# A one-column write, waited for, between groups of four indirect row transfers on GpSimd

**Profiler page.** One profiled execution on the slowest core, in us unless ns is written; L12 is line 12 of the kernel. 1 busy time (PEld: TensorE's weight loads), 2 busy tenths in 40 slices (PEclk: granted clock), 3 DMA queues, 4 the chain that ended last, 5 costly groups with the idle time before them and its releaser, 6 DMA issues.

```text
span 142.8 us, 2058 instructions
## 1 busy us (share of the span) xinstructions
PE 110.5 (77%) x684; PEld 88.3 (62%) x684; DVE 93.6 (66%) x207; ACT 86.9 (61%) x197; POOL 85.2 (60%) x102
## 2 busy tenths in 40 slices
PE   5984999599995999999998979979999999000000
PEld 5974996256434866486697968959889799000000
DVE  5279616998999960106515639999992769943590
ACT  3039952144374948975799998739679496703550
POOL 8059780003787877778778777898787777800000
PEclk9999999999999999999999999999999999965555
DMA  3799769997111112112112111111111111128997
GB/s 105 226 300 381 294 270 405 329 393 317 37 51 46 55 37 57 57 40 52 42 54 55 37 55 40 38 37 37 37 55 60 55 39 57 55 78 282 333 303 198
DMA packets 14346, 19.27 MB, mean 135 GB/s; under 512 B 1664, under 2 KB 10112, under 8 KB 14336
## 3 DMA queue, kind: packets, MB, share of 16 engines
q1 hardware_dynamic: 9888, 13.63, 28.0%
q0 software_dynamic: 2048, 4.20, 10.1%
q10 hardware_dynamic: 2400, 1.32, 3.2%
HBM read 10.76 MB, written 8.39 MB: 134 GB/s over the span
## 4 chain that ended last, share of the span: by engine, by line
PE 34%; DVE 20%; DMA 12%; ACT 12%; POOL 9%; issue 8%; SPq 1%; POOLq 1%; DVEq 0%; ACTq 0%
PE bank L429 7%; POOL xn_tok L351 6%; DVE xnT L871 6%; PE bank L497 5%; PE bank L387 5%; DMA x_tok<-in_x 4%; DMA dec<-y_rows 4%; PE bank L484 4%; PE bank L486 3%; PE bank L485 3%; DVE inp L867 3%; ACT sq L633 3%; PE bank L397 2%; DVE xg_lo L847 2%; PE bank L418 2%
## 5 line engine op out<-in xcount | busy, mean ns | idle before, releaser
L351 POOL DMA_INDIRECT xn_tok<-xn_rows,idx_in x32 | 37.7, 1178 | 23.1 <-DVE idx_out L803 13.6
L358 POOL DMA_INDIRECT y_rows<-xn_tok,idx_out x32 | 33.5, 1047 | 10.1 <-issue 9.1
L497 PE MATMUL bank<-w_raw,h_sb 128*128 128x128 f32 x256 | 29.9, 275 | 0.0
L497 PEld LDWEIGHTS bank<-w_raw,h_sb 128*128 128x128 f32 x256 | 29.2, 192 | 0.0
L620 ACT ACTIVATE h_sb<-bank 128x512 f32<-128x512 f32 x32 | 19.0, 597 | 11.5 <-PE bank L486 9.5
L484 PE MATMUL bank<-xg_hi,w_hi 128*128 128x512 f32 x32 | 14.0, 438 | 4.6 <-DVE xg_lo L847 4.6
L429 PE MATMUL bank<-xc,par 128*128 128x512 f32 x32 | 15.3, 602 | 0.2 <-ACT dec L593 0.2
L847 DVE TENSOR_TENSOR xg_lo<-bank,xg_hi 128x512 fp32r<-128x512 f32 x8 | 5.5, 688 | 12.8 <-ACT xg_hi L614 12.8
L813 DVE TENSOR_TENSOR w_lo<-w_raw,w_hi 128x512 fp32r<-128x512 f32 x8 | 5.5, 682 | 12.1 <-ACT w_hi L610 12.1
L486 PE MATMUL bank<-xg_hi,w_lo 128*128 128x512 f32 x32 | 12.6, 393 | 0.0
L485 PE MATMUL bank<-xg_lo,w_hi 128*128 128x512 f32 x32 | 12.5, 391 | 0.0
(11 more groups left out here) (111 smaller groups left out, 206.9 us busy)
## 6 DMA issues: line engine op xcount, KB each, us to landing
w_raw<-in_weights SPq DMA_DIRECT2D x8, 512.0 KB, 6.5
y_rows<-sca SPq DMA_DIRECT2D x4, 512.0 KB, 4.5
dec<-y_rows SPq DMA_DIRECT2D x8, 256.0 KB, 5.9
x_tok<-in_x SPq DMA_DIRECT2D x3, 512.0 KB, 8.5
xn_rows<-xn_tok SPq DMA_DIRECT2D x3, 512.0 KB, 2.9
out<-dec SPq DMA_DIRECT2D x4, 256.0 KB, 3.4
out<-dec ACTq DMA_DIRECT2D x4, 256.0 KB, 3.2
x_tok<-in_x SPq DMA_DIRECT2D x2, 256.0 KB, 4.9
```

The costliest lines, as they stand in the source:

```text
L351: g.indirect_dma_start(gathered[:, s * D:(s + 1) * D], None, xn_rows, bass.IndirectOffsetOnAxis(ap=idx_in[:, s:s + 1], axis=0)).then_inc(g ...
L358: g.indirect_dma_start(y_rows, bass.IndirectOffsetOnAxis(ap=idx_out[:, s:s + 1], axis=0), gathered[:, s * D:(s + 1) * D], None).then_inc(s ...
L497: last = mm(tile_of(e, s), h_sb[:, k * CAP + s * P:k * CAP + (s + 1) * P], w_raw[:, e, F + k * D:F + (k + 1) * D], start=(k == 0), stop=(k ...
```

**Starting point.**

| | before |
|---|---|
| time, median of 3 runs (lowest to highest) | 145.35 us (144.4 to 145.95) |
| the profiled execution: its time | 144.58 us |
| the profiled execution: its span | 142.8 us |
| PE, DVE, ACT, POOL busy | 110.5, 93.6, 86.9, 85.2 us |
| POOL: 32 gathers, 32 scatters, busy | 37.7, 33.5 us |
| mean granted TensorE clock | 0.94 of full speed |

**Computes.**

```python
xn = layernorm(x)                                # 4096 tokens x 128
# attention part: conv of 4 taps, gates r and i, scan over each sequence
a = a_base ** (8 * sigmoid(xc @ W_r.T + b_r))
h = scan(a, sqrt(1 - a*a) * sigmoid(xc @ W_i.T + b_i) * xc)
o = h @ W_out.T
attn = o * rsqrt(mean(o*o) + EPS) * gamma
# mixture of experts: E = 8, F = 512, cap = 512
probs = softmax(xn @ Wr); eidx = argmax(probs)
slot = position of the token in its expert's list (kept if < cap)
dispatch[eidx, slot] = token
xe = xn[dispatch]                                # gather of rows
ye = relu(xe @ W1) @ W2
y[dispatch] += ye * p_tok                        # scatter of rows
out = x + attn + y
```

**Modification.** A new tile `pad` of one column and a new semaphore `paused` are added. Ahead of each group of four gathers and ahead of each group of four scatters, GpSimd writes `pad` and waits until that write has counted the semaphore up. There are 16 such pauses: one for each of the 8 gather groups and the 8 scatter groups.

```diff
+        pad = sb("pad", [P, 1])
...
+        paused = sem("paused")
...
             pool.wait_ge(xn_out, 16 * NU)
             pool.wait_ge(tp_done, NH)
+            pauses = [0]
+
+            def pause():
+
+                g.memset(pad[:, :], 0.0).then_inc(paused, 1)
+                pauses[0] += 1
+                pool.wait_ge(paused, pauses[0])
+
             pool.wait_ge(idx_done, 1)
             AHEAD = 4
             for e in range(AHEAD):
+                pause()
                 gather(e)
             pool.wait_ge(idx_done, 2)
             pool.wait_ge(zero_out, 16 * C)
             for e in range(E):
+                pause()
                 scatter(e)
                 if e + AHEAD < E:
+                    pause()
                     gather(e + AHEAD)
```

**After the run.** Slower: a run takes 1.1% more time than it did.

| | before | after |
|---|---|---|
| median of 16 runs each | 145.57 us | 147.05 us |
| ratio, 95% interval | | 1.0108 (1.0075 to 1.014) |
| the profiled execution: its time | 144.58 us | 146.88 us |
| the profiled execution: its span | 142.8 us | 145.1 us |
| POOL: 32 gathers, 32 scatters, busy | 37.7, 33.5 us | 36.8, 34.5 us |

What follows compares the result with a forecast made beforehand. The prediction took GpSimd's stream of 64 indirect transfers, with next to no slack, to bound the kernel: 16 pauses at 0.38 us, 6.1 us, less about 0.5 us hidden, +5.6 us on 145.35 us, 151.0 us, range 147.6 to 155.0 us.

Steps and rivals of the forecast that it cites:

- GpSimd's stream sets the end: GpSimd's 64 indirect transfers, 34.5 to 125.3 us: next to no slack, so what is added to the stream reaches the end.
- the cost of a pause, 0.38 us: At each of 16 pauses: write of 0.10 us, semaphore's return and next transfer's fresh start, estimated 0.38 us; together 6.1 us.
- The prediction's lower bound: Low case for the 16 pauses in GpSimd's stream: 0.15 us a pause, +2.4 us.
- main sum: Over GpSimd's stream: 16 x 0.38 = 6.1 us, less about 0.5 us hidden, +5.6 us.
- The step on hidden time: Where GpSimd waited for VectorE in mid-stream (0.7 us): about 0.5 us of the pauses' 6.1 us may fall into it.
- The rival of the prediction: GpSimd's queue: pauses drain work behind the transfers' 9.8 us excess, time stays 145.4 us; chance of within 1% 0.10.

**Why the time rose, and by a quarter of what was forecast.**

**The main cause.** GpSimd waits for its own one-column write between the groups. The wait makes the gap 0.39 us instead of 0.30, 15 times in a stream of 64 transfers with almost no slack whose end sets the end of the kernel: 1.35 us of the 1.48 us by which the median rose. With the same 16 writes and no wait, the ratio to the kernel before was 0.999 (0.9958 to 1.0023); with the waits it is 1.0108 (1.0075 to 1.014).

**That GpSimd's stream sets the end was right.** The prediction read this from 64 transfers that follow each other from 34.5 to 125.3 us at their own pace. The stream became 1.48 us longer in the traces and the median rose by as much; with four pauses at each place the stream, counted from the indices, became 9.7 us longer and the median rose by 9.8 us.

**The step that failed is the cost of a pause, 0.38 us.** The forecast was +5.6 us: 16 pauses at 0.38 us, less 0.5 us hidden in a wait. The 0.38 us were taken from between a bound near zero and the 0.8 us from the indices' last write to the first gather, read as the price of a fresh start behind a wait. Measured: 0.09 us. Two things were missed:

- The 0.30 us between two transfers is not a gap in which GpSimd can do nothing. The write starts the moment a transfer ends and runs inside that gap. Without the wait it vanishes there entirely (0.11 + 0.19 = 0.30 us); with it, 0.09 us stick out (0.11 + 0.28).
- The 0.8 us are no price of a wait. The delay from the indices to the first gather was 0.79 us with nothing in between, 0.82 to 0.83 us with a write and its wait or the write alone, and 0.90 us with four writes and waits; behind the last of those four only 0.30 us were left. Most of that delay runs beside whatever is put into it, once, at the first transfer. The only later wait of the kernel before gave no sign of it either: in mid-stream a scatter began 0.29 us after the end of VectorE's copy (79.44 to 79.73 us), about the usual gap. Together with the write of 0.10 us it would have given the price, since the usual gap falls away: 0.10 + 0.29 - 0.30 = 0.09 us.

With 0.09 us in its place the sum is 16 x 0.09 = 1.4 us. Less the 0.36 us that were hidden and with 0.43 us for one long write it is 1.5 us, against the 1.48 us measured. The prediction's lower bound, 0.15 us a pause or +2.4 us, leaves out the hidden 0.5 us that its main sum takes off, and it was still too high.

**A write holds nobody back, a wait for it does.** The Trainium skill, page "GPSIMD Engine Reference", section "Instruction dispatch", says of a finished instruction: "Completion (step 4) gates whatever *waits on the instruction's semaphore*; it does not hold back the next Pool instruction." The traces agree: without the wait a transfer started at 69.52 us while a write ran from 69.22 to 69.77 us, and with it the next transfer began 0.28 us behind the write's end (68.66 + 0.54 = 69.20 us, then 69.49 us).

**The step on hidden time was of the right kind.** The place where GpSimd waited 0.66 us for VectorE in mid-stream was to swallow about 0.5 us; GpSimd, which came later, found the copy done and had only its 0.28 us behind the pause, so 0.36 us were swallowed. But one write that took 0.54 us gave 0.43 us back.

**The rival of the prediction fell.** The transfers' excess over 0.96 us each, 9.8 us in all, might have been work that a pause lets drain. They took 71.2 us before and 71.3 us after, and the longest came beside the same work of VectorE: 2.02 us at 89.14 us before, 1.98 us at 89.68 us after.

```profile
89.14 2.02 POOL L351 DMA_INDIRECT xn_tok<-xn_rows,idx_in  x1 [0.30 <-issue]
```

```profile
89.68 1.98 POOL L353 DMA_INDIRECT xn_tok<-xn_rows,idx_in  x1 [0.30 <-issue]
```

**A shift in one trace is not an effect.** The profiled execution of the changed kernel has its first gather 0.52 us later. Of this 0.49 us was there when the indices were written, ahead of every pause. With only the first pause left in, the ratio was 1.0007 (0.9966 to 1.0048) and the time from the indices to the first gather 0.83 us.

**What to carry to other kernels.**

On an engine that issues transfers back to back, a small instruction with no wait behind it can vanish in the gap between two of them; waiting for it is what lengthens the stream. Before a delay behind a wait is taken as the price of every wait, look for a second place in the trace that waited: here the first showed 0.8 us, the other 0.29 us, no more than the usual gap of 0.30 us, and the pause cost 0.09 us. Take for that place one where the engine did sit idle for longer than its usual gap, and check in the kernel's text which result it waits for. If a stream without slack sets the end, its added length is the time added, so the price of one added step is worth the care; here a factor of four in it made the error.

**What the runs showed of the hardware.**

The longest indirect transfers begin while VectorE works on some 1,000 columns. VectorE's timeline of the kernel after around two places:

```profile
68.36 0.81 DVE L866 TENSOR_SCALAR sca<-sca 128x1024 f32<-128x1024 f32 x1
69.10 1.20 DVE L873 SCALAR_TENSOR_TENSOR inp<-inp,xc 128x1024 f32<-128x1024 f32 x1
...
89.65 1.19 DVE L880 TENSOR_TENSOR inp<-inp,sca 128x1024 f32<-128x1024 f32 x1
```

The gather that began at 89.68 us took 1.98 us, 1.02 us above the usual 0.96, beside a tensor-tensor operation of 1.19 us with both inputs in SBUF. The one-column write at 68.66 us, 0.54 us long instead of 0.11, ended at 69.20 us, as VectorE's first operation did (68.36 + 0.81 = 69.17 us). How much of the operation is left when the transfer starts seems to matter. In the kernel before, a gather that began at 89.14 us, with 1.20 us of VectorE's operation to go, took 2.02 us; one that began at 42.29 us, with 0.20 us to go (an operation of 1,016 columns, 41.21 to 42.49 us), took 1.01 us. GpSimd seems to be held up until the VectorE operation that is running at its start ends; no run here took the VectorE operations away, so this is read from the times that coincide. The Trainium skill has such a rule, in "SBUF — State Buffer", section "Who interferes with whom": a VectorE instruction with two SBUF inputs contends with a GpSimd instruction that reads SBUF, and one in a two-port mode with any GpSimd instruction. The first place agrees with it if a gather's issue reads its indices through SBUF, the second if the operation from `sca` to `sca` ran in a two-port mode; the trace shows neither directly. A pause moved such collisions here (a scatter at 69.49 us took 1.67 us, its counterpart before, at 68.47 us, 1.06 us) and the sum of the transfers stayed the same.

One thing stays open: behind four writes and waits a scatter started only after 0.61 to 0.65 us, a gather after 0.27 us, while behind a single pause both started after 0.27 to 0.28 us.
